# Mixes and scans that read from PSUM, sums that wait tile by tile, and a new order of steps in an eight-core macaron block

## The edit

- The three mixes read the unit's own tokens from TR, where the transpose left them, and not from yT in SBUF; the factor becomes tm - 1 (made once, in a fourth small vector). The difference still reads yT. TR is free for the next user when the last mix has read it, where it was free after ACT's copy.
- ACT writes e1 over the keys in AT, in PSUM, and both scans read it there; AT is free after the later scan, where it was free after ev.
- A sum group's first steps wait each for their own tile of the group before, where both waited for the whole of it.
- At the start, the first transpose waits for the first tile alone.
- One pair's weighing (5) is one wide DVE operation instead of four on ACT; pair 5 of unit 1 of the second mixture (21) goes from sum to wa. The norms 1 and 2 of the first mixture go from ACT to DVE, and the product wkvr of unit 0 from DVE to POOL. The moments give up a spacer before them, and relu waits for the constants once.
- ORDER is new throughout.

```diff
@@ -31,35 +31,35 @@
-SCALED = (((), (1,), (0, 1), (0, 1)), ((0,), (0,), (0,), ()))
-NORM_ON_ACT = [('0', 1), ('0', 2), ('L', 1), ('L', 2), ('L', 3), ('1', 0), ('1', 1), ('1', 2)]
+SCALED = (((), (1,), (0, 1), (0, 1)), ((0,), (0, 1), (0,), ()))
+NORM_ON_ACT = [('L', 1), ('L', 2), ('L', 3), ('1', 0), ('1', 1), ('1', 2)]
 ORDER = """
...
-stat0.0 mom0.0 rstd0.0 norm0.0 w1hi.0 w1lo.0 gatew.0 yT0.0 hi0.0 lo0.0 up.0 w1hi.1 stat0.1 mom0.1 b2hi.0 score0.0
-wa.8 diff.0 down.7 xb0.1 relu.4 down.6 mix_k.0 mix_r.0 sum.7 cs0.2 zero.1 fold.8 join.8 up.9 down.4 mix_v.0 sum.6
-yT0.3 kv.0 sum.4 relu.9 hi0.3 tanh.0 down.9 dec.0 statL.1 lo0.3 cT0.2 up.12 momL.1 ev.0 rstdL.1 wa.9 negL.1 scanB.0
...
-y2T.2 y2.2 sum.14 sum.15 up.18 diffP.2 mix_k.2 up.16 mix_v.2 relu.17 relu.16 relu.18 statL.3 o.1 kv.2 score1.0 x2.1
-momL.3 stat1.1 rstdL.3 sc1.0 dec.2 down.16 mom1.1 best1.0 negL.3 mix_r.2 rstd1.1 comb1.0 ev.2 neg1.1 wa.16 scanB.2
...
+zero.0 stat0.0 mom0.0 rstd0.0 gatew.0 norm0.0 w1hi.0 yT0.0 hi0.0 lo0.0 w1hi.1 w1lo.0 score0.0 stat0.1 up.0 vectors.0
+mom0.1 w1lo.1 rstd0.1 sc0.0 w1hi.2 up.1 relu.0 w1lo.2 best0.0 up.2 norm0.1 b2hi.0 w1hi.3 comb0.0 down.0 w1lo.3 relu.2
...
+y2.0 comb0.2 relu.8 diff.0 down.7 cs0.2 rsumC.0 wa.9 mix_k.0 mix_v.0 kv.0 mix_r.0 fold.9 sum.7 down.6 dec.0 join.9
+up.11 sum.6 yT0.3 tanh.0 cT0.2 down.8 hi0.3 ev.0 cC0.2 statL.1 relu.11 up.10 lo0.3 momL.1 wa.8 scanB.0 rstdL.1 up.12
...
+rcp0.1 r.1 hi1.0 shL.2 bias0.3 join.12 down.15 normL.2 lo1.0 rr.1 xb0.3 y2T.2 sum.14 score1.0 y2.2 up.16 diffP.2 sc1.0
+wkvrP.1 up.17 mix_k.2 relu.16 mix_v.2 x1b.1 kv.2 mix_r.2 relu.17 sum.15 o.1 tanh.2 dec.2 down.16 best1.0 x2.1 comb1.0
...
@@ -112,15 +112,15 @@
     EMPTIES = {
-        "TR": {"yT0": "lo0", "yT1": "lo1", "y2T": "y2", "o": "x2"},
+        "TR": {"yT0": "lo0", "yT1": "lo1", "y2T": "mixes", "o": "x2"},
         "SM": {"score0": "sc0", "score1": "sc1", "cT0": "cC0", "cT1": "cC1", "bias0": "xb0", "bias1": "xb1"},
-        "AT": {"rsum": "rsumC", "kv": "ev", "r": "rr"},
+        "AT": {"rsum": "rsumC", "kv": "scans", "r": "rr"},
     }
 
     bank_uses = {b: [s for s in order if s[0] in EMPTIES[b]] for b in EMPTIES}
     z_uses = [j for s, j in order if s == "up"]
     o_uses = [j for s, j in order if s == "down"]
-    s_uses = [j for s, j in order if s == "wa"]
+    s_uses = [j for s, j in order if s in ("wa", "waD")]
 
@@ -152,6 +152,8 @@
         neg_2w = sb("neg_2w", [P, 1])
+        tm_less_one = sb("tm_less_one", [P, 3])
+        less_one = [tm_less_one[:, k:k + 1] for k in (COLS.index("tmk"), COLS.index("tmv"), COLS.index("tmr"))]
         minus_half = sb("minus_half", [P, TILES])
@@ -193,7 +195,6 @@
         rec = mixed_in["r"]
-        e1 = sb("e1", [P, T])
         e2 = sb("e2", [P, T])
@@ -330,21 +331,31 @@
 
+        def weighed(j):
+            return (scaled_dve, nth("waD", j)) if ("waD", j) in order else (scaled_made, nth("wa", j))
+
         def o_emptied(j):
             if scaled(j):
-                return scaled_made, nth("wa", j)
+                return weighed(j)
             return sum_step[split(j)[0]], sums(j) + PAIR * TILES
 
         def ffn_made(f, u):
 
             return sum_step[f], sums(summed(f, u)[-1]) + PAIR * TILES
 
-        EMPTIED_BY = {"y2": yT_made, "x2": x2_made, "rsumC": r_sum_made, "ev": ev_made, "rr": rr_made}
+        EMPTIED_BY = {"x2": x2_made, "rsumC": r_sum_made, "rr": rr_made}
         for f in range(2):
             EMPTIED_BY |= {f"lo{f}": lo_made[f], f"sc{f}": sc_made[f], f"cC{f}": combT_made[f], f"xb{f}": xb_made[f]}
 
         def bank_nth(bank_name, step, i):
             return bank_uses[bank_name].index((step, i)) + 1
+
+        def mixed(u):
+            m = max("kvr", key=lambda m: order.index((f"mix_{m}", u)))
+            return mix_made[m], nth(f"mix_{m}", u)
+
+        def scanned(u):
+            return (a_made if order.index(("scanA", u)) > order.index(("scanB", u)) else b_made), u + 1
 
@@ -353,7 +364,9 @@
             by = EMPTIES[bank_name][before]
-            return EMPTIED_BY[by], nth(by, k)
+            if by == "mixes":
+                return mixed(k)
+            return scanned(k) if by == "scans" else (EMPTIED_BY[by], nth(by, k))
 
@@ -436,7 +449,7 @@
                 n = s_uses.index(j)
-                pool.wait_ge(scaled_made, nth("wa", j))
+                pool.wait_ge(*weighed(j))
                 nc.gpsimd.tensor_tensor(fold[:, n % S_RING], S[:, n % S_RING, 0:UNIT], S[:, n % S_RING, UNIT:2 * UNIT],
@@ -466,13 +479,6 @@
 
-            def mix_r(u):
-                pool.wait_ge(diff_made, diff_count(u))
-                pool.wait_ge(pack_in, 16)
-                nc.gpsimd.tensor_scalar(mixed_in["r"][:, toks(u)], diff[:, toks(u)], col["tmr"], None, ALU.mult).then_inc(mix_r_scaled, 1)
-                pool.wait_ge(mix_r_scaled, nth("mix_rP", u))
-                nc.gpsimd.tensor_tensor(mixed_in["r"][:, toks(u)], mixed_in["r"][:, toks(u)], yT[:, toks(u)], ALU.add).then_inc(mix_r_pool, 1)
-
             def receive(u):
@@ -539,7 +545,8 @@
                 act.wait_ge(z_full, nth("up", j))
-                act.wait_ge(pack_in, 16)
+                if nth("relu", j) == 1:
+                    act.wait_ge(pack_in, 16)
                 for k in range(PAIR):
@@ -550,10 +557,7 @@
             def receptance(u):
-                if ("mix_rP", u) in order:
-                    act.wait_ge(mix_r_pool, nth("mix_rP", u))
-                else:
-                    act.wait_ge(mix_made["r"], nth("mix_r", u))
+                act.wait_ge(mix_made["r"], nth("mix_r", u))
                 nc.scalar.activation(rec[:, toks(u)], mixed_in["r"][:, toks(u)], ACT.Tanh, scale=0.5).then_inc(rec_made, 1)
@@ -563,11 +567,11 @@
                 nc.scalar.activation(e2[:, n], AT_K, ACT.Relu, bias=w_minus_u[:, 0:1], scale=-1.0).then_inc(under_made, 1)
-                nc.scalar.activation(e1[:, n], AT_K, ACT.Relu, bias=u_minus_w[:, 0:1]).then_inc(over_made, 1)
+                nc.scalar.activation(AT_K, AT_K, ACT.Relu, bias=u_minus_w[:, 0:1]).then_inc(over_made, 1)
                 act.wait_ge(under_made, at)
                 nc.scalar.activation(e2[:, n], e2[:, n], ACT.Exp, scale=-1.0).then_inc(e2_made, 1)
                 act.wait_ge(over_made, at)
-                nc.scalar.activation(e1[:, n], e1[:, n], ACT.Exp, bias=neg_2w[:, 0:1], scale=-1.0).then_inc(e1_made, 1)
+                nc.scalar.activation(AT_K, AT_K, ACT.Exp, bias=neg_2w[:, 0:1], scale=-1.0).then_inc(e1_made, 1)
 
@@ -594,6 +598,7 @@
                 nc.vector.tensor_scalar(neg_2w[:], col["w"], -2.0, None, ALU.mult).then_inc(vectors_made, 1)
+                nc.vector.tensor_scalar(tm_less_one[:], pack[:, 0:3], -1.0, None, ALU.add).then_inc(vectors_made, 1)
 
@@ -616,7 +621,6 @@
                     dve.wait_ge(stats[k], nth(f"stat{k}", u))
-                    apart(dve)
                     for n in tiles(u):
@@ -636,6 +640,8 @@
                                                        ALU.subtract, ALU.mult)
+                        if (k, n) == ("0", 0):
+                            last.then_inc(first_tile_normed, 1)
                     last.then_inc(normed_dve[k], 1)
@@ -705,7 +711,7 @@
                 steps = [(k, c) for c in range(TILES) for k in range(PAIR)] if by_tile else [(k, c) for k in range(PAIR) for c in range(TILES)]
-                done_at = {c: sums(mine[at - 1]) + PAIR * TILES if at else 0 for c in range(TILES)}
+                done_at = {c: sums(mine[at - 1]) + PAIR * TILES - (TILES - 1 - c) if at else 0 for c in range(TILES)}
                 for n, (k, c) in enumerate(steps):
@@ -718,6 +724,18 @@
 
+            def scale_outputs(j):
+                f, u, p = split(j)
+                n = s_uses.index(j)
+                dve.wait_ge(down_done, nth("down", j))
+                dve.wait_ge(comb_made[f], nth(f"comb{f}", u))
+                if n >= S_RING:
+                    dve.wait_ge(fold_made, nth("fold", s_uses[n - S_RING]))
+                weights = comb[f][:, here(u), PAIR * p:PAIR * (p + 1)].rearrange("p c k -> p k c").unsqueeze(3).to_broadcast([P, PAIR, TILES, P])
+                nc.vector.tensor_tensor(S[:, n % S_RING].rearrange("p (k c d) -> p k c d", k=PAIR, c=TILES),
+                                        o_bank(j).rearrange("p (k c d) -> p k c d", k=PAIR, c=TILES), weights,
+                                        ALU.mult).then_inc(scaled_dve, 1)
+
             def difference(u):
@@ -728,8 +746,10 @@
                     dve.wait_ge(diff_made, diff_count(u))
-                    nc.vector.scalar_tensor_tensor(out=mixed_in[m][:, toks(u)], in0=diff[:, toks(u)], scalar=col[f"tm{m}"],
-                                                   in1=yT[:, toks(u)], op0=ALU.mult, op1=ALU.add).then_inc(mix_made[m], 1)
+                    if u == 0:
+                        dve.wait_ge(vectors_made, 4)
+                    nc.vector.scalar_tensor_tensor(out=mixed_in[m][:, toks(u)], in0=diff[:, toks(u)], scalar=less_one["kvr".index(m)],
```

(58 more changed lines are left out.)

## The program it belongs to

```python
def layernorm(x): return (x - mean(x)) / sqrt(var(x) + 1e-5)

def ffn(x):                                   # mixture of 8 experts, the best 2 of each token
    scores = x @ gate_w + gate_b
    comb = top-2 scores kept, the others 0
    h = maximum(einsum('nd,edh->neh', x, w1) + b1, 0)
    eo = einsum('neh,ehd->ned', h, w2) + b2
    return einsum('ne,ned->nd', comb, eo)

def attn(x):
    x_sh = x shifted by one token (zeros first)
    key, value = x*tmk + x_sh*(1-tmk), x*tmv + x_sh*(1-tmv)
    receptance = sigmoid(x*tmr + x_sh*(1-tmr))
    k, v, r = key @ Wk.T, value @ Wv.T, receptance @ Wr.T
    # over time: q = max(u+k, w); e1 = exp(-w-q); e2 = exp(u+k-q)
    #            a = e1*a + e2*v; b = e1*b + e2; wkv = a/b
    return (wkv * r) @ Wo.T + bo

x = x + 0.5 * ffn(layernorm(x))
x = x + attn(layernorm(x))
x = x + 0.5 * ffn(layernorm(x))
```

## Where the time went without the edit

| | |
|---|---|
| time, median of 3 runs | 91.06 us (90.2 to 91.58) |
| the profiled execution's own time | 90.85 us |
| span of its slowest core | 88.8 us (8 cores: 87.3 to 88.8) |
| busy: PE / DVE / ACT / POOL | 76.8 / 75.0 / 56.3 / 39.5 us |
| chain that ended last: DVE / PE / POOL / issue | 20% / 16% / 14% / 8% of the span |
| granted TensorE clock, eight cores | 0.992 to 1.0 |
| DVE: mixed_k, mean of 4; mixed_v, mean of 4 | 589 ns; 473 ns |
| DVE: scan of A_, first; mean of the 3 later ones | 666 ns; 724 ns |
| DVE: wkvr, the one product on DVE | 703 ns |
| DVE: neg_mean, mean of 5 | 160 ns |
| ACT: the copy yT<-TR, mean of 4 | 387 ns |
| longest waits of PE: for comb_split on POOL; for ident; for w_lo on DVE | 2.0; 1.6; 1.3 us |

### Its profile

One profiled execution on the slowest core, in us unless ns is written; L12 is line 12 of the kernel. 1 busy time (PEld: TensorE's weight loads), 2 busy tenths in 40 slices (PEclk: granted clock), 3 DMA queues, 4 the chain that ended last, 5 costly groups with the idle time before them and its releaser, 6 DMA issues.

```text
span 88.8 us, 2036 instructions; the slowest of 8 cores (87.3 to 88.8 us)
## 1 busy us (share of the span) xinstructions
PE 76.8 (87%) x588; PEld 71.8 (81%) x588; DVE 75.0 (84%) x296; ACT 56.3 (63%) x159; POOL 39.5 (44%) x90
## 2 busy tenths in 40 slices
PE   2999599999898999999679892989899998899940
PEld 2998499989797889979469791979779996799830
DVE  0354897999699999999979999799989979987891
ACT  6013799639664896979955886769769096137300
POOL 6120756014871099249956199750773066010000
PEclk9999999999999999999999999999999999999999
DMA  1879400000000000000000000000000000211001
GB/s 31 182 184 308 173 8 0 4 7 0 0 4 0 0 0 11 0 0 0 4 0 0 0 7 0 0 0 0 0 0 7 0 7 0 85 34 45 14 0 59
DMA packets 3178, 2.60 MB, mean 29 GB/s; under 512 B 304, under 2 KB 2784, under 8 KB 3168
## 3 DMA queue, kind: packets, MB, share of 16 engines
q1 hardware_dynamic: 2688, 2.23, 8.4%
q10 hardware_dynamic: 480, 0.26, 1.5%
HBM read 1.96 MB, written 0.52 MB: 28 GB/s over the span
## 4 chain that ended last, share of the span: by engine, by line
DVE 20%; PE 16%; POOL 14%; issue 8%; ACT 1%; POOLq 0%; DVEq 0%
PE O L890 6%; DVE OUT L716 6%; DVE X L716 4%; POOL rstd L417 3%; PE Z L864 2%; POOL fold L440 2%; POOL XA L454 2%; POOL rstd_L L417 2%; PE Z L865 2%; PE Z L868 2%; DVE st L612 1%; POOL var_eps L415 1%; DVE X L783 1%; POOL comb_split L432 1%; DVE comb L680 1%
## 5 line engine op out<-in xcount | busy, mean ns | idle before, releaser
L890 PE MATMUL O<-w_f,H 128*128 128x128 f32 x252 | 33.2, 277 | 1.0 <-DVE OUT L716 0.4
L890 PEld LDWEIGHTS O<-w_f,H 128*128 128x128 f32 x252 | 30.4, 191 | 2.3 <-DVE OUT L716 0.9
L545 ACT ACTIVATE H<-Z,pack 128x256 f32<-128x256 f32 x64 | 26.0, 481 | 6.8 <-PE Z L868 6.8
L864 PE MATMUL Z<-y_hi,w_hi 128*128 128x256 f32 x64 | 20.1, 314 | 1.3 <-DVE w_lo L590 1.3
L868 PE MATMUL Z<-y_lo,w_hi 128*128 128x256 f32 x64 | 18.3, 285 | 0.5 <-DVE y_lo L645 0.5
L865 PE MATMUL Z<-y_hi,w_lo 128*128 128x256 f32 x64 | 17.9, 279 | 0.0
L864 PEld LDWEIGHTS Z<-y_hi,w_hi 128*128 128x128 f32 x64 | 12.1, 189 | 1.4 <-issue 1.3
L868 PEld LDWEIGHTS Z<-y_lo,w_hi 128*128 128x128 f32 x64 | 12.0, 188 | 1.0 <-DVE y_lo L645 0.9
L716 DVE SCALAR_TENSOR_TENSOR OUT<-O,comb,OUT 128x128 f32<-128x128 f32 x42 | 12.1, 342 | 0.5
L865 PEld LDWEIGHTS Z<-y_hi,w_lo 128*128 128x128 f32 x64 | 12.1, 189 | 0.0
L508 ACT ACTIVATE S<-O,comb 128x128 f32<-128x128 f32 x32 | 9.1, 371 | 2.9 <-DVE comb L680 2.9
(11 more groups left out here) (100 smaller groups left out, 146.7 us busy)
## 6 DMA issues: line engine op xcount, KB each, us to landing
w_f<-w SPq DMA_DIRECT2D x1, 512.0 KB, 7.8
out<-OUT SPq DMA_DIRECT2D x8, 64.0 KB, 1.6
X<-x SPq DMA_DIRECT2D x3, 128.0 KB, 7.7
w_f<-w SPq DMA_DIRECT2D x2, 128.0 KB, 5.4
w_f<-w SPq DMA_DIRECT2D x1, 256.0 KB, 7.1
att_T<-att_w SPq DMA_DIRECT2D x1, 256.0 KB, 6.9
X<-x ACTq DMA_DIRECT2D x1, 128.0 KB, 6.8
pack<-packed ACTq DMA_DIRECT2D x1, 78.5 KB, 2.2
```

The costliest lines, as they stand in the source:

```text
L545: last = nc.scalar.activation(h_slot(j)[:, toks(k)], z_bank(j)[:, toks(k)], ACT.Relu, bias=b1_col[:, e:e + 1])
L864: nc.tensor.matmul(z, w1_hi[:, e], y_hi[f][:, toks(u)], start=True, stop=False)
L890: last = nc.tensor.matmul(out_bank(j, c)[:, at:at + P], h_slot(j)[:, at:at + P], w2_f[:, PAIR * p + k], start=True, stop=True)
```

## On the chip

The kernel now needs 4.8% less time.

| | before | after |
|---|---|---|
| time, median of 4 runs each | 91.16 us | 86.43 us (86.37 to 86.62) |
| ratio, 95% interval | 1 | 0.952 (0.944 to 0.959) |
| span, the middle of eight cores | 87.75 us | 83.75 us |
| busy DVE / POOL / ACT / PE, slowest core | 75.0 / 39.5 / 56.3 / 76.8 us | 72.4 / 38.5 / 54.1 / 75.4 us |

The change takes 4.7 us away, where 1.4 was forecast. The forecast range began at 88.0 us. Medians are over all executions of a kernel, while ratios leave out those in a slower state, in which the cores of one die run longer at a lower granted clock, so a median can lie above what its ratio says.

What follows compares the result with a forecast made beforehand. The middle was taken as bound by DVE and PE in turn. DVE's net -1.1 us and 0.8 from waits made 1.9, some 1.0 on the path; with 0.4 at the start, -1.4 us: 89.7 us, range 88.0 to 91.7.

Steps and rivals of the forecast that it cites:

- the place: Middle of the kernel, 40 to 60 us: DVE busy 9.3 to 9.4 us in ten, PE down to 8.4 and 8.0.
- what the shorter reads bring to the path: DVE savings from PSUM operands: eight mixes 0.9 us, B_'s later scans 0.55, A_'s 0.15, before the share on the path.
- Of these 1.9 us some 1.0 lies on the path: DVE's net 1.1 us plus 0.8 guessed for the per-tile waits; about 1.0 us was to shorten the kernel.
- The mean of 495 ns for a normalised tile: Four normalisations moved to DVE, priced at 495 ns each, were to add 2.0 us there.
- the ledger of DVE's work: Sum of DVE time added and saved by reads, normalisations, sums, weighing, wkvr and the fourth vector: net -1.1 us.
- the half that counts as forecast: Share of DVE's savings taken to lie on the path: some 1.0 of 1.9 us.
- The mixes (-0.9 us): Eight DVE mixes, 602 ns for r and 589 for k, were to take 478 with one operand in PSUM.
- B_'s scans (-0.55): B_'s later scans on DVE, 867 ns each, were to reach the first's 683 with e1 in PSUM.
- The start: Unit 1's normalisation no longer queues behind ACT's relus, first transpose starts one tile earlier: about 0.4 us saved.
- The end: Where PE and then the last sums set the time; nearly the same list of steps, so no gain expected.
- The strongest way to the other side: Longer holds of TR and AT cost some 0.8 us in each of four units, DVE's norms delay the opening: about 93.5 us.

## Review

### Why the prediction was wrong in size and right in direction

The forecast was 89.7 us (88.0 to 91.7); the kernel took 86.43. The direction of the central figure and the place (DVE full from 40 to 60 us, PE starved behind it) were right, though the larger chance, 0.52, was put on a time within 2%. The sum was not.

**The main cause of the 4.7 us.** DVE operations that read two SBUF operands and POOL operations that run beside them slow each other; the change takes one operand of the mixes (which blend a token with the one before it) and of the scans (the recurrence over time) out of SBUF, in an order that can bear the longer hold of the bank that this needs. With mixes and scans put back to SBUF and all else as changed, the kernel took 89.34 us, ratio 0.988 against 0.952: the reads are worth about 3.3 us (the spans, 87.05 against 83.75 us, say the same). With the mixes alone put back the ratio was 0.975, which gives the mixes some 2.1 us and the scans some 1.2; the middle of the eight cores' spans gives each 1.65. The new order with all the old code took 90.61 us (0.996, its interval holds 1). The old order with all the new code, the mixes reading from the transposes' bank among it, took 93.97 us, and without that read 88.48 us (0.981). The remaining 0.8% between 0.996 and 0.988 are the waits, the first tile, a spacer before the moments and the holds together; of them only the sums' waits were tried alone, and they came out at 0.25 us by the spans and 1.1 us by the ratios.

**The step that failed: what the shorter reads bring to the path.** The prediction added up DVE's savings, 1.6 us of them from the reads, and let about half of its 1.9 us count ("Of these 1.9 us some 1.0 lies on the path"), so the reads were worth some 0.8 us in it; they measured 3.3. They were priced as DVE time of the kernel before alone. The Trainium skill, "SBUF — State Buffer", section "Who interferes with whom", says that a DVE instruction with two SBUF inputs contends with a GpSimd (POOL) instruction that reads SBUF, and that one with at most one SBUF input, outside the modes that use two ports, does not. The traces agree: in the new order a mix with both operands in SBUF took 0.47 to 0.49 us with no wide POOL operation beside it and 0.81 to 0.95 beside one, and never more than 0.48 with one operand in PSUM. POOL is the partner, and pays as well: rstd, the inverse root of a variance, took 0.96 to 1.16 us beside a scan with its operands in SBUF and 0.71 to 0.72 beside one that read e1 in PSUM; in all POOL was busy 2.3 us less with the scans changed alone, and DVE no less. POOL's rstd releases the next normalisation, and POOL stood at 14% of the slowest core's chain before and at 3% after. That share was on the page; its operations were taken as fixed.

**The mean of 495 ns for a normalised tile was a mixture.** Four more of them were to add 2.0 us to DVE. Ten take 3.0 us where six took 2.7: alone such a tile takes 340 ns, and the mean of before held the last unit's pair, 1.54 us beside two POOL operations in the kernel before and 0.60 in the changed one, where POOL's fold starts only at its end. This term alone was off by 1.7 us. With 0.3 in place of 2.0 the ledger of DVE's work reads -2.8 us and not -1.1; measured, its busy time fell by 2.6, from 75.0 to 72.4 us. That they are so close is in part luck: negating the means for the attention's norm, which the sum left as it was, rose by 1.0 us, while other groups fell. Nor does this term explain the miss: with it put right, and the rest and the half that counts as forecast, the sum gives 88.8 us.

**The mixes (-0.9 us) and B_'s scans (-0.55) were sized about right** for the kernel before: the twelve mixes went from 6.7 to 5.7 us, the three later scans of B_ from 2.6 to 2.2. Their means were mixtures too: two of a core's twelve mixes took 0.94 to 1.0 us and one of its three scans 1.1, all beside wide POOL operations, while the rest took 0.45 to 0.49 and 0.75. In the new order the same mixes from SBUF cost 686, 655 and 572 ns (v, k and r), or 7.7 us for the twelve, more than in the old order, since they follow on each other beside POOL. So the read is worth more there than before could show.

**The start, where 0.4 us was expected, shows no gain.** The first transpose, which now waits for one tile, starts at 6.0 us in both kernels, unit 1's at 11.3 before and 11.7 after, and unit 0's first mix at 23.9 and 24.8 (middle of the cores). The gain comes later: the first mixes of units 1, 2 and 3 start 1.0, 2.7 and 2.4 us earlier than before.

**The end, where nothing was expected,** gave something: from the last unit's addition of the attention's output to the end of the last sum it took (median of the cores) 15.8 us before and 14.5 after. In the new order with old code it took 14.8, but that addition came 1.0 us later than before, so the order only moved the work.

**The strongest way to the other side was a true mechanism, and its 93.5 us came close in part by luck.** The bank TR, held through the difference and the mixes, made PE wait 4.4 us for the last mix of a unit when the old order ran with the new code; the time came out at 93.97. But on the three cores that kept their granted clock the span was only a good 1 us above that of before. On the other five the clock fell behind the longest of these waits, 1.8 us (on the slowest core to 0.84 to 0.87 over ten-microsecond windows), and the forecast had no such term. The changed kernel's order avoids the wait. Whether an order leaves a bank free in time can be read from the list of steps, and the prediction did not use that to tell the two cases apart.

### What to carry to other kernels

Before pricing a DVE operation by its mean, split it by what POOL does at the same time: where one shape has two durations, as the mixes with 0.47 and 0.94 us here, the short one is the operation's own price, and the rest depends on what runs beside it. An operand moved to PSUM can be worth more on POOL than on DVE, so look which engine the chain passes through beside the one that is changed. It also keeps a bank occupied, and needs the steps that next use the bank to come later; try such a read and its order together, since here the order alone gave 0.4%, the new code in the old order cost 3.6% (without the mixes' read it gave 1.9%), and both together gave 4.8%.

### What the runs showed of the hardware

- A tiny DVE operation can be caught as well: negating two means per row (128x2, SBUF to SBUF) took 0.10 us in one place and 0.64 in the changed kernel, where it started beside POOL's fold. Its mean rose from 136 to 453 ns on most cores (275 on two), more than that of any other group of DVE, while it stayed at 0.13 us in the kernel with mixes and scans back in SBUF, whose steps fall elsewhere in time. From the timelines, the changed kernel first, then the one with mixes and scans back in SBUF:

```profile
41.85 0.73 POOL L453 TENSOR_TENSOR fold<-S 128x256 f32<-128x256 f32 x1
41.97 0.64 DVE L632 TENSOR_SCALAR neg_mean_L<-mv_L 128x2 f32<-128x2 f32 x1
```
```profile
42.63 0.10 DVE L633 TENSOR_SCALAR neg_mean_L<-mv_L 128x2 f32<-128x2 f32 x1
```

- A pair of normalised tiles, SBUF to SBUF, took 1.54 us beside a fold and a join on POOL (128x256 each), and 0.60 beside short POOL operations. Before, then after:

```profile
73.28 1.54 DVE L637 TENSOR_SCALAR Y<-X,mv,rstd 128x128 f32<-128x128 f32 x2
```
```profile
69.71 0.60 DVE L641 TENSOR_SCALAR Y<-X,mv,rstd 128x128 f32<-128x128 f32 x2 [0.77 <-POOL rstd L430]
```

- The mixes of two SBUF operands that slow to 0.81 to 0.95 us also stretched POOL's X1B beside them, from 0.64 to 0.82 us.
